# Layer 1 of a two-layer graph attention: the weighing turned over, with a dense high tile copied by ScalarE

### Which function is being tuned?

```python
def layer0(x, inlayer2, adj, W1, w2, b2, w3, b3):
    in_fts = inlayer2 @ W1.T
    logits = adj * ((in_fts @ w2 + b2)[:, None] + (in_fts @ w3 + b3)[None, :])
    coefs = softmax(leaky_relu(logits, 0.01) - 1e9 * (1 - adj), axis=1)
    return coefs @ x

def layer1(x, adj, beta):
    norm2 = norm(x, axis=1, keepdims=True)
    cos = beta[0] * (x @ x.T) / (norm2 @ norm2.T + 1e-7)
    return softmax(cos + (1 - adj) * -1e9, axis=1) @ x

x = layernorm(x + layer0(...))
x = layernorm(x + layer1(x, adj, beta))
```

### What does the change do?

- The group grows from two j tiles to four, so weights, high and low tiles are 2048 wide and a chunk of 16 j tiles has four groups instead of eight. Scores are made three (wide) groups ahead instead of four (narrow) ones; two PSUM slots of 1024 are still used, and each group has two exponentials.
- The exponential is written into the weights tile itself and masked in place. ScalarE then copies the weights to a dense bf16 tile (the high part), after the exponential of the following group in its order. VectorE subtracts that dense tile.
- Weighing is turned over: the x1 rows (high and low halves) are stationary, the weights move, 512 columns a matmul, three matmuls a j tile, and the block's sums stand transposed in one accumulator. At each block's end ScalarE takes them out of PSUM and TensorE transposes them back.
- The last column of x1's halves is replaced by ones and zeros in layer 0, so that the row sums come with the same matmuls. Layer 0 computes the normed rows from y with one more small step.
- The transposes of the normed rows and the sums of columns move from ahead of the blocks into block 0, but for the first four rounds. The block loops are unrolled.

```diff
@@ -23,9 +23,9 @@
 BLK = 512
 NB = N // BLK
 TB = BLK // P
-GJ = 2
+GJ = 4
+GW = GJ * BLK
 NG = JT // GJ
-GW = GJ * BLK
 CJ = 16
 NC = JT // CJ
 CG = CJ // GJ
@@ -35,12 +35,6 @@
 SJ = 4
 NS = JT // SJ
 OFF = 2 * NS // NC
...
 PC = 8
 SLOPE = 0.01
 EPS = 1e-5
@@ -55,9 +49,10 @@
 UR = 4
 LR = 3
 SLOTS = (0, 1, 2, 0, 1, 2, 0, 1, 2, 0, 1, 2, 0, 1, 2, 1)
-MR = 4
-AHEAD = 4
-E0 = 12
+ER = 4
+LW = 3
+AHEAD = 3
+E0 = 13
 E1 = 6
 XR = 3 * D
 
...
+    def norm_d():
+        dve.wait_ge(s_rn, b + 1)
+        nc.vector.scalar_tensor_tensor(out=n2[:, :], in0=rnorm[:, :], scalar=XS, in1=rstd[:, :],
+                                       op0=ALU.mult, op1=ALU.mult).then_inc(s_step, 1)
...
+        mov = sb("mov1", [P, JT, 2, D], F16)
         xnt = sb("xnt", [P, 2, N], F16)
         mask = sb("mask1", [P, CJ * BLK // 2], U16)
...
+        wts = sb("wts", [P, ER * GW], F32)
+        low = sb("low", [P, LW, GW], BF16)
+        high = sb("high", [P, LW, GW], BF16)
+        xn_rows = sb("xn_rows", [P, LS, GJ * D], F32)
+        ident16 = sb("ident16", [P, P], F16)
+        ones = sb("ones1", [P, 1], F16)
+        tiny = sb("tiny1", [P, 1], F32)
         inv = sb("inv1", [P, TB], F32)
-        y = sb("y1", [P, TB, D], F32)
-        x1_blk = sb("x1_blk", [P, TB * D], F32)
-        result = sb("result", [P, TB, D], F32)
         stats = sb("stats1", [P, TB, 6], F32)
         mv = sb("mv1", [P, TB, 2], F32)
         ve = sb("ve1", [P, TB], F32)
         rstd = sb("rstd1", [P, TB], F32)
         shift = sb("shift", [P, TB], F32)
-        acc = ctx.enter_context(nc.psum_tensor("acc1", [P, TB, 512], F32))
-        scores = ctx.enter_context(nc.psum_tensor("scores", [P, 2, GJ, BLK], F32))
+        x1_blk, y = f["x_blk"], f["y"]
+        result = f["x1_flat"][:, 0:TB * D].rearrange("p (t d) -> p t d", t=TB)
+        turned = f["x1_flat"][:, TB * D:2 * TB * D]
+        acc = ctx.enter_context(nc.psum_tensor("acc1", [P, 2, BLK], F32))
+        turn = ctx.enter_context(nc.psum_tensor("turn1", [P, 2, BLK], F32))
+        scores = ctx.enter_context(nc.psum_tensor("scores", [P, 2, 2, BLK], F32))
+        back = turn[:, 0, :].rearrange("p (i d) -> p i d", i=TB)
         mask8 = mask[:, :].bitcast(U8)
...
+        xn_in = xn_rows[:, :, :].rearrange("p s d -> p (s d)").bitcast(F16).rearrange("p (t d) -> p t d", d=2 * D)
...
+            for k in range(NG):
+                if k == 8:
+                    store_x1(nc, sp, f, xs_rows, NB - 1)
+                if k == NG - 1:
 
                     sp.wait_ge(f["s_st"], 16 * (NB + 1))
 
...
+                wait(sp, s_turn, k - LS + 1)
+                sp.dma_start(xn_rows[:, k % LS, :].rearrange("p (t d) -> p t d", d=D),
+                             xs_rows[:, k * GJ:(k + 1) * GJ, 2 * D:3 * D]).then_inc(s_xn[k % LS], 16)
+                if k % 2 == 1:
+                    sp.dma_start(mov_rows[:, (k - 1) * GJ:(k + 1) * GJ, :],
+                                 xs_rows[:, (k - 1) * GJ:(k + 1) * GJ, D:2 * D]).then_inc(s_mov[k // 2], 16)
             load_x1(0)
             with sp.Fori(1, NB) as b:
                 load_x1(b)
                 store(b - 1)
             store(NB - 1)
-            sp.wait_ge(s_st, 16 * (NB + 1))
+            sp.wait_ge(s_st, 16 * NB)
 
         @block.tensor
         def _(pe):
...
+            def turn_rows(k):
+                pe.wait_ge(s_xn[k % LS], (k // LS + 1) * 16)
+                wait(pe, s_thi, k)
+                wait(pe, s_tlo, k)
                 for half in range(2):
...
+                    for i in range(GJ):
+                        mm = nc.tensor.matmul(turn[:, half, i * P:(i + 1) * P],
+                                              xn_in[:, k % LS * GJ + i, half * D:(half + 1) * D], ident16[:, :],
                                               start=True, stop=True, skip_group_check=True)
                 mm.then_inc(s_turn, 1)
...
+            def add_up():
+                for j in range(JT):
+                    for half in range(2):
+                        mm = nc.tensor.matmul(acc[:, 1, 0:1], mov[:, j, half, :], ones[:, :],
+                                              start=(j == 0 and half == 0), stop=(j == JT - 1 and half == 1),
+                                              skip_group_check=True)
+                mm.then_inc(s_cs, 1)
+            def make_scores(b, g):
+                if b == 0:
+                    pe.wait_ge(s_thi, g + 1)
+                    pe.wait_ge(s_tlo, g + 1)
+                for part in range(2):
+                    wait(pe, s_exps, 2 * (b * NG + g) + part - 1)
+                    for j in range(2):
+                        jt = g * GJ + part * 2 + j
+                        for m, (left, right) in enumerate(((0, 0), (0, 1), (1, 0))):
+                            mm = nc.tensor.matmul(scores[:, part, j, :], xnt[:, left, jt * P:(jt + 1) * P],
+                                                  xnt[:, right, b * BLK:(b + 1) * BLK], start=(m == 0), stop=(m == 2))
+                    mm.then_inc(s_scores, 1)
+            def weigh(b, g):
+                n = b * NG + g
+                if b == 0:
+                    pe.wait_ge(s_mov[g // 2], 16)
+                if n == NG:
+                    pe.wait_ge(s_tiny, 1)
+                pe.wait_ge(s_low, n + 1)
                 for j in range(GJ):
...
+                    jt = g * GJ + j
+                    tall = high[:, n % LW, j * BLK:(j + 1) * BLK]
+                    short = low[:, n % LW, j * BLK:(j + 1) * BLK]
+                    first, last = g == 0 and j == 0, g == NG - 1 and j == GJ - 1
+                    for m, (half, weights) in enumerate(((0, tall), (1, tall), (0, short))):
+                        mm = nc.tensor.matmul(acc[:, b % 2, :], mov[:, jt, half, :], weights,
+                                              start=(first and m == 0), stop=(last and m == 2), skip_group_check=True)
+                mm.then_inc(s_used, 1)
+            def turn_back(b):
+                pe.wait_ge(s_out, b + 1)
+                wait(pe, s_step, (b - 1) * E1 + 2)
                 for i in range(TB):
...
+                    mm = nc.tensor.transpose(back[:, i, :], turned[:, i * P:(i + 1) * P], ident[:, :])
+                mm.then_inc(s_back, 1)
+            pe.wait_ge(s_one, 1)
+            for k in range(AHEAD + 1):
+                turn_rows(k)
             for g in range(AHEAD):
...
+                make_scores(0, g)
+            for n in range(NB * NG):
+                b, g = n // NG, n % NG
+                weigh(b, g)
+                if b == 0 and g + AHEAD + 1 < NG:
+                    turn_rows(g + AHEAD + 1)
+                if b == 0 and g == NG - 3:
+                    pe.wait_ge(s_mov[LOADS - 1], 16)
+                    add_up()
+                if b and g == 2:
+                    turn_back(b - 1)
+                if n + AHEAD < NB * NG:
+                    make_scores((n + AHEAD) // NG, (n + AHEAD) % NG)
+            turn_back(NB - 1)
 
         @block.scalar
         def _(act):
...
+            x1_high(nc, act, f, NB - 1)
+            xn_high(nc, act, f, NB - 1)
+            def keep_turned(k):
                 act.wait_ge(s_turn, k + 1)
...
+                nc.scalar.activation(xnt[:, 0, k * GJ * P:(k + 1) * GJ * P], turn[:, 0, :], ACT.Copy).then_inc(s_thi, 1)
+            def make_exps(n):
+                wait(act, s_low, n - ER + 1)
+                for part in range(2):
+                    act.wait_ge(s_scores, 2 * n + part + 1)
+                    at = (n % ER * 2 + part) * 2 * BLK
+                    nc.scalar.activation(wts[:, at:at + 2 * BLK], scores[:, part, :, :].rearrange("p j i -> p (j i)"),
+                                         ACT.Exp, bias=beta_shift[:, 0:1],
+                                         scale=beta_scale[:, 0:1]).then_inc(s_exps, 1)
+            def make_high(n):
+                act.wait_ge(s_wts, n + 1)
+                wait(act, s_used, n - LW + 1)
+                nc.scalar.activation(high[:, n % LW, :], wts[:, n % ER * GW:(n % ER + 1) * GW],
+                                     ACT.Copy).then_inc(s_high, 1)
+            def take_sums(b):
+                act.wait_ge(s_used, (b + 1) * NG)
+                if b == 0:
+                    act.wait_ge(s_tiny, 1)
+                    act.wait_ge(f["s_st"], 16 * (NB + 1))
+                wait(act, s_back, b)
+                nc.scalar.activation(turned, acc[:, b % 2, :], ACT.Identity, bias=tiny[:, 0:1]).then_inc(s_out, 1)
 
             def finish_norm(b):
                 act.wait_ge(s_step, (b + 1) * E1)
 
-                act.wait_ge(s_st, b * 16 + 16)
+                wait(act, s_st, b * 16)
                 for i in range(TB):
                     nc.scalar.activation(result[:, i, :], y[:, i, :], ACT.Identity, bias=shift[:, i:i + 1],
                                          scale=rstd[:, i:i + 1]).then_inc(s_norm, 1)
 
...
+            for k in range(AHEAD + 1):
+                keep_turned(k)
+            for n in range(NB * NG):
```

(193 more changed lines are left out.)

79 lines of the change are left out of this document (10 added, 69 removed).

### Where does the old version spend its time?

How to read it: one execution, slowest core, us unless ns; L and a number is a source line. 1 busy time by engine, 2 the same in 40 slices (tenths; PEclk the granted TensorE clock), 3 DMA queues, 4 the chain that set the end, 5 groups by cost and what they waited for, 6 DMA issues and landing times.

```text
span 2560.0 us, 54636 instructions
## 1 busy us (share of the span) xinstructions
PE 2463.4 (96%) x20063; PEld 1534.9 (60%) x20190; DVE 2343.2 (92%) x4181; ACT 1439.1 (56%) x1953; POOL 145.7 (6%) x69
## 2 busy tenths in 40 slices
PE   6699999999999999979999999999999999999998
PEld 6555555555555555546666666666666666666665
DVE  6889999998998999968999999999999999999998
ACT  2677777777777777744444444444444444444444
POOL 1000000000000000000000000000000000000000
PEclk9999999999999999999999999999999999999999
DMA  7588888888888888850000000000000000000000
GB/s 241 182 272 286 287 288 287 286 284 285 285 287 286 287 288 285 281 159 22 5 4 8 8 4 4 8 4 8 4 8 4 8 4 8 4 4 8 8 4 9
DMA packets 192130, 320.42 MB, mean 125 GB/s; under 512 B 6374, under 2 KB 55846, under 8 KB 192038
## 3 DMA queue, kind: packets, MB, share of 16 engines
q1 hardware_dynamic: 188710, 306.44, 35.8%
q0 software_dynamic: 3328, 12.58, 1.5%
HBM read 302.19 MB, written 16.81 MB: 125 GB/s over the span
## 4 chain that ended last, share of the span: by engine, by line
issue 56%; DVE 0%; POOL 0%; ACT 0%; POOLq 0%; ACTq 0%
POOL rstd L1119 0%; ACT result L1097 0%; POOLq L1117 0%; DVE y L581 0%; POOL rstd L644 0%; DVE stats L545 0%; ACTq L885 0%; DVE mv L553 0%; DVE inv L574 0%; DVE ident L1123 0%; DVE ve L558 0%; DVE shift L1208 0%; DVE y L579 0%; POOL rnorm L646 0%; DVE ones L1124 0%
## 5 line engine op out<-in xcount | busy, mean ns | idle before, releaser
L1077 ACT ACTIVATE exps<-scores,beta_shift,beta_scale 128x1024 f32<-128x1024 f32 x512 | 615.8, 1205 | 706.7 <-PE scores L1014 629.3
L786 ACT ACTIVATE upper<-f_row,f2big 128x512 bf16<-128x512 f32 x1024 | 655.1, 710 | 281.2 <-PE acc L748 277.4
L1031 PE MATMUL acc<-mov,wts 128*128 128x257 f16 (+1 forms) x4096 | 749.6, 275 | 5.9 <-DVE low L1175 4.5
L1014 PE MATMUL scores<-xnt 128*128 (+1 forms) x3072 | 746.7, 379 | 0.0
L1033 PE MATMUL acc<-mov,low 128*128 128x129 f16 (+1 forms) x4096 | 719.5, 222 | 0.0
L1167 DVE TENSOR_TENSOR wts<-exps,mask 128x1024 f32<-128x1024 f32 x512 | 619.1, 1220 | 41.6 <-ACT exps L1077 36.1
L1175 DVE TENSOR_TENSOR low<-wts 128x1024 bf16<-128x1024 f32 x512 | 618.4, 1218 | 0.0
L748 PE MATMUL acc<-upper,xw 128*128 128x512 bf16 x1922 | 582.6, 379 | 33.6 <-DVE lower L842 25.5
L748 PE MATMUL acc<-lower,xw 128*128 128x512 bf16 x2047 | 609.9, 379 | 0.1
L1031 PEld LDWEIGHTS acc<-mov,wts 128*128 128x128 bf16 x4096 | 404.7, 99 | 131.7 <-issue 33.2
L1033 PEld LDWEIGHTS acc<-mov,low 128*128 128x128 bf16 x4096 | 405.2, 99 | 54.6
(11 more groups left out here) (121 smaller groups left out, 751.3 us busy)
## 6 DMA issues: line engine op xcount, KB each, us to landing
stage<-in_adj SPq DMA_DIRECT2D x256, 1024.0 KB, 5.4
x_scratch<-x_flat SPq DMA_DIRECT2D x16, 768.0 KB, 6.6
space<-in_L_gnn_inlayer POOLq DMA_DIRECT2D x8, 1024.0 KB, 11.0
f_row<-f_scratch SPq DMA_DIRECT2D x16, 256.0 KB, 5.3
x_blk<-in_x SPq DMA_DIRECT2D x16, 256.0 KB, 5.4
wts<-x_scratch SPq DMA_DIRECT2D x8, 512.0 KB, 6.7
mov<-x_scratch SPq DMA_DIRECT2D x8, 512.0 KB, 7.1
x_blk<-x_scratch SPq DMA_DIRECT2D x16, 256.0 KB, 2.8
```

What stands on the lines that cost most here:

```text
L786: ins = nc.scalar.activation(upper[:, g % UR, j * BLK:(j + 1) * BLK], f1_row[:, par, :], ACT.Relu, bias=f2big[:, jt:jt + 1], scale=BIG)
L1014: mm = nc.tensor.matmul(scores[:, slot, j, :], xnt[:, left, ds((g * GJ + j) * P, P)], xnt[:, right, ds(b * BLK, BLK)], start=(m == 0), sto ...
L1031: nc.tensor.matmul(acc[:, i, 0:M1N], wts_hi[:, at + 1:at + 2 * P:2], mov[:, g * GJ + j, ONE:M1], start=False, stop=False, skip_group_check ...
L1077: nc.scalar.activation(exps[:, g % 2, :], scores[:, g % 2, :, :].rearrange("p j i -> p (j i)"), ACT.Exp, bias=beta_shift[:, 0:1], scale=be ...
```

### How long did it take before?

| what | before |
|---|---|
| median of 3 runs (lowest, highest) | 2564.18 us (2559.95, 2567.14) |
| the profiled execution, its span | 2561.77 us, 2560.0 us |
| PE busy | 2463.4 us (96%) |
| PE weight loads busy | 1534.9 us (60%) |
| DVE busy | 2343.2 us (92%) |
| ACT busy | 1439.1 us (56%) |
| POOL busy | 145.7 us (6%) |
| granted TensorE clock, mean | 0.997 of full speed |

### What happened to the run time?

Change in run time: +9.1%.

The changed kernel takes 2796.75 us (median; 2795.24 to 2798.71), the kernel before 2564.28 us: a ratio of 1.0909, with a 95% interval from 1.089 to 1.0927. It is 9% slower. The prediction was 2780 us, in a range from 2715 to 2840 us.

The account below looks back on a forecast made before the run. The prediction took a closed dependency loop of 24.7 us a chunk in layer 1, with no engine full, to bound the kernel: 2564 + 205 (loop) + 15 (block ends) - 22 (earlier start) + 18 (block 0) = 2780 us, range 2715 to 2840.

Parts of the forecast that it names:

- That by work alone the change would help: Steady layer 1: TensorE's work falls from 21.5 to 20.8 us a chunk, VectorE's is 19.7 us.
- a kernel whose loop does not close: Rival for layer 1: TensorE's 20.8 us a chunk bounds it, about 2525 us in all; any faster result had chance 0.06.
- The long loop: Layer 1, each chunk: masks round to low(3) take 24.7 us, 3.2 more than before, +205 us over 64 chunks.
- The copy's 2.2 us: ScalarE's copy of a group's 2048-wide weights, estimated at 2.2 us within the chunk's loop.
- the growth of 3.2 us a chunk: Layer 1: the loop's 24.7 us a chunk against 21.5 before, +205 us over 64 chunks.
- Block ends: Ends of layer 1's blocks: copies, transposes and steps partly in the loop add an estimated 15 us.
- Layer 1 forecast to start 22 us earlier: Layer 1 starts near 1136 instead of 1158 us, since the turned rows begin at 1131: -22 us.
- The rest of the transposes in block 0: Block 0: the turned rows' remainder, the column sums and copies return about 18 us.

### Why was the prediction right, and where its sizes were off?

**The main cause.** The kernel became slower because the engines' program orders closed a loop around each chunk of 16 j tiles (four groups, 0 to 3): the last low part, low(3), waited for ScalarE's copy; ScalarE had put the copy behind the next group's exponential; and that exponential's scores stood on TensorE behind the weighing of group 1. The loop takes 24.4 us, where the chunk had taken 21.7 us on average before, and it repeats 64 times. It is order, not work: with the scores made four groups ahead instead of three, and nothing else altered, the kernel took 2552.57 us instead of 2796.75. With only ScalarE's order at the chunk's end swapped it took 2627.37 us.

The forecast had this mechanism, and its 2780 us lie within 1% of the measured time. That closeness is in part luck: three of its sizes were off, and one cost had no term.

**That by work alone the change would help: right, by less than forecast.** TensorE's own work had been put at 20.8 us a chunk. With the scores made four groups ahead a chunk took 21.3 us, block ends in it, against 21.7 before. The forecast had named about 2525 us for a kernel whose loop does not close; that run took 2552.57 us. Its block 0 was 31 us longer than before (117.0 against 85.9 us), for the reason told below.

**The long loop, forecast at 24.7 us a chunk: right, and sized within 2%.** It was added up from the masks, weights 0 and 1, low(0), two weighings and two sets of scores, an exponential, the copy and low(3). In a chunk without block-end work and at full clock the trace shows 24.4 us from masks to masks. The copy's 2.2 us was too much: it took 1.90, though a straight line through the two durations behind the estimate (0.597 us for 512, 1.205 for 1024) would give 2.4. The Trainium skill, ScalarE: Activation LUTs, Rules for kernel authors, budgets about 0.3 us for an activation whose bias is a pointer operand, and 0.83 ns an element. By that an estimate for 2048 elements is 2.0 us; this copy has no such bias, and the measured 1.90 us lies a little below the estimate. The chunk before had been put at 21.5 us and took 21.74, so the growth of 3.2 us a chunk was forecast too large: the loop alone is 2.6 us more.

**Block ends, forecast at 15 us in all, and a cost without a term.** A chunk, block ends in it, grew by 3.49 us (25.23 less 21.74, each the mean of 59), or 223 us over 64, where loop and block ends had been forecast at 205 and 15 us. The sum was right and its make-up was not, because the waits themselves cost TensorE's clock. Five chunks of the changed kernel (length, TensorE busy, granted clock); the first and the last stand at the same place in their blocks:

```profile
1672.29:1696.66 24.37, 20.79 (x98) 1.00 0.00 1
1999.99:2025.18 25.19, 22.32 (x101) 1.00 0.04 11
2025.18:2051.26 26.08, 21.89 (x92) 0.93 0.04 11
2051.26:2075.64 24.38, 20.96 (x96) 1.00 0.00 1
2075.64:2101.71 26.07, 22.49 (x98) 0.93 0.00 1
```

The two chunks with a granted clock of 0.93 take 1.7 us more than the two of 24.4 us, which have the full clock. In the first of them TensorE had been idle for 3.43 us before 2033.76, and then ran at half clock, 1.2 GHz:

```profile
2000.00:2002.00 2.00, 1.95 (x10) 1.00 0.00 0
...
2034.00:2036.00 2.00, 2.00 (x6) 0.50 0.00 0
```

Six matmuls in 2 us instead of ten. Of the 59 chunks from block 1 to the last, 23 hold such a stretch, which adds about 38 us to them (each set beside the chunks at full clock in the same place of a block). The small steps at block ends add about 12 us, most of it in each block's second chunk (25.19 us), and the loop alone about 156 us: 206 in all. Scaled to 59 chunks, the forecast had 189 for the loop, 14 for the block ends and nothing for the clock: 203. So a loop growth sized 33 us too large and a missing 38 us all but cancelled. The half clock went with the loop: in the three runs with a shorter loop the granted clock is 1.00 in each of the 200 us windows from 1300 to 2500 us.

**Layer 1 forecast to start 22 us earlier: mis-sized, 18 us.** The masks of the first chunk start at 1141.35 instead of 1159.21 us. The first round of turned rows was transposed at 1128.1 us, but VectorE copied it out of PSUM only at 1134.9, since it now does all steps for the last rows of layer 0 first, where it had mixed them before and copied from 1131.0; the second round's transposes waited for that copy.

**The rest of the transposes in block 0, forecast at 18 us: the worst term, 28 us.** Block 0 grew by 42 us, of which 4 x 3.5 us is what every chunk grew by. The forecast showed no working for its 18 us. The operations alone, by the trace, come to about the same: twelve rounds of 0.6 us of transposes and 0.7 us of copying, and 3.3 us of column sums, are 19 us. What they queue behind decides instead. TensorE turns four row tiles for each group and first waits until ScalarE and VectorE have copied the round before. ScalarE's copy of turned rows stands in its order behind an exponential, whose scores follow the last transposes, and behind the copy of the weights. That is a second ring, met in every group but the last of a chunk (start, length, idle before):

```profile
1222.16 2.44 ACT L1072 ACTIVATE wts<-scores,beta_shift,beta_scale 128x1024 f32<-128x1024 f32 x2 [2.10 <-PE scores L1009]
1224.50 1.90 ACT L1080 ACTIVATE high<-wts 128x2048 bf16<-128x2048 f32 x1
1226.30 0.59 ACT L1064 ACTIVATE xnt<-turn 128x512 f16<-128x512 f32 x1
```

```profile
1226.99 0.61 PE L985 MATMUL turn<-ident,xn_rows 128*128 128x128 f16 x8 [1.04 <-issue]
...
1236.30 1.01 PE L985 MATMUL turn<-ident,xn_rows 128*128 128x128 f16 x8 [3.52 <-DVE xnt L1131]
1237.11 5.22 PE L1009 MATMUL scores<-xnt 128*128 128x512 f16 x12
```

TensorE's transposes start 0.1 us after ScalarE's copy of turned rows ends (1226.89), and the sets at 1213.34, 1220.16 and 1226.99 us stand 6.8 us apart, where a quarter of a chunk had taken 5.4 us before. At a chunk's end, at 1236.30, the wait is 3.5 us, for VectorE's copy, which stands behind low(3), and the scores behind it ran in part at half clock: 5.22 us for twelve matmuls instead of 2.75. The chunk's long loop is not what these waits hang on. With only ScalarE's order at the chunk's end swapped, low(3) no longer waited, yet block 0 took 117.3 us, the sets stood 6.8 us apart and TensorE still waited 3.5 us at 1228.46, 0.1 us after ScalarE's copy of turned rows, now behind two copies of weights; with the scores four groups ahead it was 117.0 us, again with sets 6.8 us apart. With ScalarE's copies of the weights taken out, and all transposes left in, the sets stood 5.7 us apart, its matmuls waited ahead of none of them, and block 0 took 97.6 us.

The end of the kernel, one chunk and the last norm, grew by 4.6 us, 1.1 more than a chunk did, which the forecast had left out: 223 + 28 + 1 - 18 makes the 235 us between the two profiled spans, within rounding.

**What remains.** With the copy moved, or taken out, the kernel stayed 2% above the kernel before, at 22.5 and 22.7 us a chunk. The sum for that, made before these runs, had been 22.5 us, for a second loop over pairs of groups: low, weigh, scores of three groups on, exponential, weights, low again. With the copy moved, waits of weights for the exponential (116 us from 1300 to 2500) and of TensorE for low (69 us) fit it; no run was made that breaks this loop alone. Which parts of the gain over the kernel before, with the scores four groups ahead, come from wider operations and which from fewer weight loads was not tried.

### What carries over to other kernels?

When no engine is full after a change, add up the loop, not the work: walk from an operation back to its own next occurrence through semaphores and through each engine's program order, and compare that length with the busiest engine's work for the same period. Widening a group lengthens every stage of such a loop, so the distance by which scores run ahead, counted in groups, may not shrink with it; here three wide groups were 12 j tiles ahead where four narrow ones had been 8, and still too few, and one more group of distance was worth 244 us. The Trainium skill, Perfetto Trace Analysis, Optimization Strategy, says to look for the gaps on the engine and for the semaphore that ends each one; here three engines' gaps pointed at one another in a ring, and following them round gave the loop, 24.4 us by the trace.

Work that is moved from a prologue into a loop is to be priced by its place in each queue. In block 0 copies of turned rows of 0.6 us on ScalarE and 0.7 us on VectorE held TensorE up for 1.0 us in most groups and 3.5 us at the ends of chunks, since they stood behind the exponential, the copy of the weights and low(3). With the copies of the weights taken out, block 0 took 97.6 us instead of 127.9.

### What did the runs show of the hardware that was not expected?

- Idle gaps can cost twice. From block 1 of the changed kernel on, all nine gaps of 3.43 us without a matmul, and 15 of the 52 gaps from 2.3 to 3.2 us, were followed within 2 us by about 3 us at 0.50 of TensorE's clock (1.2 GHz); a gap of 2.89 us was followed by half clock in two cases and not in two others. Each such stretch added up to 1.7 us to a chunk of 24.4. In the steady blocks of the three other runs, where the longest gap was 0.95 us, the clock was 1.00.
- A strided 16-bit half of a float32 tile as the moving operand of a 512-column matmul took 388 ns against 380 for a dense tile, and VectorE's subtraction took 2284 ns against 2286. The dense copy bought 2% in the one and nothing in the other.
- ScalarE copied 2048 float32 elements out of SBUF to bf16 in 1.90 us, while its exponential of 1024 out of PSUM took 1.20 us.
